# Moving low-part subtractions between GpSimd and VectorE in a four-layer graph network kernel

## What was changed

The low parts of count tiles 0 to 3 go from GpSimd to VectorE, placed between its row work, and ScalarE makes the high part of the first row tile ahead of that of the second count tile. In the opening, ScalarE makes the high parts of weight blocks 0 to 2 before the square root, as each block lands; GpSimd makes their low parts; VectorE makes only that of block 3, last, and takes the low part of transposed tile `t-4` after it has normalised tile `t`.

```diff
@@ GpSimd
+        for u in range(3):
+            wait(w_hi, u + 1)
+            gp.tensor_tensor(WL[:, u, :], RAW[:, u, :], f(WH[:, u, :]), ALU.subtract).then_inc(w_ready, 1)
...
-        for t in range(4):
-            wait(G["chi"], t + 1)
-            gp.tensor_tensor(CGL[:, t % 2, :], CG[:, t % 2, :], f(CGH[:, t % 2, :]), ALU.subtract).then_inc(G["clo"], 1)
@@ ScalarE
+        for u in range(3):
+            w_hi_of(u, 0, u, u)
         root(0)
-        for u in range(4):
-            w_hi_of(u, 0, u, u)
+        w_hi_of(3, 0, 3, 3)
         transposed(0)
...
         root(2, 0, 4)
         counts_hi(0)
+        rows_hi(0)
         counts_hi(1)
-        rows_hi(0)
         rows_hi(1)
@@ VectorE
             norm_stats(0, t, X[:, t, :])
-        normalise_rows(0, X, XN0)
-        for u in range(4):
-            v.wait_ge(w_hi, u + 1)
-            lo(WL[:, u, :], RAW[:, u, :], WH[:, u, :], w_ready)
-        transposed(0)
+        norm_root(0)
+        for t in range(NT):
+            v.tensor_scalar(XN0[:, t, :], X[:, t, :], mv[:, t, 0:1], rstd[:, t:t + 1],
+                            ALU.subtract, ALU.mult).then_inc(LN["xn"], 1)
+            if t >= 4:
+                transposed(0, t0=t - 4, t1=t - 3)
+        transposed(0, t0=4, t1=NT)
+        v.wait_ge(w_hi, 4)
+        v.wait_ge(w_ready, 3)
+        lo(WL[:, 3, :], RAW[:, 3, :], WH[:, 3, :], w_ready)
...
             rows_of(1)
             rows_lo(0)
+            counts_lo(0)
             rows_of(2)
             rows_lo(1)
+            counts_lo(1)
             rows_of(3)
             rows_lo(2)
             rows_lo(3)
             add_tiles(4, NT, before + 12, counts_between)
+            counts_lo(2)
             norm_root(2, 4, NT)
             for t in range(4, NT):
                 rows_of(t)
                 if t == 5:
+                    counts_lo(3)
                     diagonal(4)
...
         for t in range(4):
             row_sum(t)
-        v.wait_ge(G["clo"], 4)
         for t in range(4, NT):
             counts_lo(t)
```

## The program it belongs to

```python
def _L0_gnn_ref(x, edge_index, Wq, bq, Wk, bk, Wv, bv):
    q = x @ Wq + bq
    k = x @ Wk + bk
    v = x @ Wv + bv
    ...
def _L1_gnn_ref(feat, W1, b1, W2, b2, eps, src, dst):
    neigh = jax.ops.segment_sum(feat[src], dst, num_segments=feat.shape[0])
    rst = (1.0 + eps[0]) * feat + neigh
    h = jnp.maximum(rst @ W1 + b1, 0.0)
    h = h @ W2 + b2
    return h + feat
...
x = x + _L0_gnn_ref(_layernorm(x), edge_index, ...)
x = x + _L0_ffn_ref(_layernorm(x)[None], ...)[0]
x = x + _L1_gnn_ref(_layernorm(x), L1_gnn_W1, ..., src, dst)
x = x + _L1_ffn_ref(_layernorm(x)[None], ...)[0]
```

## The kernel as it stood

| | |
|---|---|
| median of 3 runs (lowest to highest) | 1010.56 us (1010.51 to 1011.77) |
| profiled execution: its own time / its span | 1006.06 us / 1004.0 us |
| TensorE matmul busy | 829.0 us (83%) |
| VectorE busy | 739.8 us (74%) |
| ScalarE busy | 489.9 us (49%) |
| GpSimd busy | 363.6 us (36%) |
| chain that ended last | PE 53%, DVE 34%, issue 5%, ACT 4%, DMA 3%, POOL 1% |

### Its profile

One profiled execution on the slowest core, in us unless ns is written; L12 is line 12 of the kernel. 1 busy time (PEld: TensorE's weight loads), 2 busy tenths in 40 slices (PEclk: granted clock), 3 DMA queues, 4 the chain that ended last, 5 costly groups with the idle time before them and its releaser, 6 DMA issues.

```text
span 1004.0 us, 13429 instructions
## 1 busy us (share of the span) xinstructions
PE 829.0 (83%) x4363; PEld 650.7 (65%) x4363; DVE 739.8 (74%) x1474; ACT 489.9 (49%) x889; POOL 363.6 (36%) x243
## 2 busy tenths in 40 slices
PE   2998999988738997699999798899999978566980
PEld 2776785367517886578888576677777766345760
DVE  8898988977985545993327578787787776897548
ACT  3257776445453454224031566566566555553440
POOL 1000000000214553324341466866866666604430
PEclk9999999999867999799999999999999989967995
DMA  5010000082433446332112400200100410472334
GB/s 173 22 34 1 1 1 1 1 293 75 155 111 104 137 148 240 137 117 73 53 43 88 112 1 22 53 11 22 32 1 22 146 44 1 148 261 84 126 119 165
DMA packets 56018, 84.78 MB, mean 84 GB/s; under 512 B 9056, under 2 KB 31840, under 8 KB 55568
## 3 DMA queue, kind: packets, MB, share of 16 engines
q1 hardware_dynamic: 49872, 64.01, 19.6%
q0 software_dynamic: 6080, 19.93, 5.9%
HBM read 57.18 MB, written 22.54 MB: 79 GB/s over the span
## 4 chain that ended last, share of the span: by engine, by line
PE 53%; DVE 34%; issue 5%; ACT 4%; DMA 3%; POOL 1%; DVEq 0%; SPq 0%; POOLq 0%; ACTq 0%
PE PS L340 34%; DVE neg_max L1673 4%; PE PS L2121 3%; PE PS L2136 3%; DVE APL L1049 3%; PE PS L2135 3%; PE PS L2110 3%; DVE late_columns L1240 2%; PE PS L1792 2%; DVE stats L1057 2%; PE PS L1959 2%; DVE early_columns L1240 1%; DMA YT<-expert_rows 1%; DVE XN L1747 1%; DVE stats L1537 1%
## 5 line engine op out<-in xcount | busy, mean ns | idle before, releaser
L670 POOL TENSOR_SCALAR AP__209<-AP__209,rden 128x1024 f32<-128x1024 f32 x64 | 181.9, 2846 | 86.5 <-DVE rden L1678 85.5
L702 ACT ACTIVATE APH<-PS 128x512 fp32r<-128x512 f32 x128 | 72.0, 598 | 70.0 <-PE PS L2121 45.7
L1673 DVE TENSOR_REDUCE neg_max<-PS 128x1 f32<-128x1024 f32 x64 | 78.2, 1222 | 34.8 <-PE PS L2110 33.9
L1049 DVE TENSOR_TENSOR APL<-PS,APH 128x512 fp32r<-128x512 f32 x128 | 83.0, 679 | 23.9 <-ACT APH L702 23.6
L635 POOL MEMSET b<- 72x1024 f32 x1 | 1.0, 952 | 245.5 <-DVE neg_max L1258 245.5
L340 PE MATMUL PS<-XTH,WH 128*128 128x512 f32 x224 | 79.5, 401 | 4.7 <-DVE XTL L1049 3.5
L2121 PE MATMUL PS<-ident,AP__209 128*128 128x128 f32 x512 | 71.5, 281 | 13.0 <-DVE APL L1049 12.3
L2121 PEld LDWEIGHTS PS<-ident,AP__209 128*128 128x128 f32 x512 | 59.3, 143 | 30.0 <-issue 17.3
L340 PE MATMUL PS<-XTL,WH 128*128 128x512 f32 x224 | 77.0, 390 | 0.0
L340 PE MATMUL PS<-XTH,WL 128*128 128x512 f32 x224 | 76.9, 390 | 0.0
L988 ACT ACTIVATE AP__209<-PS,neg_max 128x1024 f32<-128x1024 f32 x64 | 71.4, 1116 | 7.7 <-DVE neg_max L1673 7.0
(11 more groups left out here) (324 smaller groups left out, 2318.7 us busy)
## 6 DMA issues: line engine op xcount, KB each, us to landing
YT<-expert_rows SPq DMA_DIRECT2D x12, 512.0 KB, 7.4
counts<-CT SPq DMA_DIRECT2D x8, 512.0 KB, 4.8
W1R<-in_L_ffn_w SPq DMA_DIRECT2D x8, 512.0 KB, 5.1
W2R<-in_L_ffn_w SPq DMA_DIRECT2D x8, 512.0 KB, 5.2
normalised<-XN SPq DMA_DIRECT2D x2, 2048.0 KB, 7.5
CG<-counts SPq DMA_DIRECT2D x8, 512.0 KB, 3.7
RAW<-in_L_gnn_W SPq DMA_DIRECT2D x16, 256.0 KB, 2.8
W1R<-in_L_ffn_W SPq DMA_DIRECT2D x8, 512.0 KB, 6.9
```

The costliest lines, as they stand in the source:

```text
L670: gp.tensor_scalar(AP_[:, i % 4, :], AP_[:, i % 4, :], rden[:, i % 4:i % 4 + 1], None, ALU.mult).then_inc(B["norm"], 1)
L702: act.activation(dst, src, Copy, **kw).then_inc(s, 1)
L1049: v.tensor_tensor(dst, src, f(hi), ALU.subtract).then_inc(s, 1)
L1673: v.tensor_reduce(out=neg_max[:, i % 4:i % 4 + 1], in_=banks(2 * (i % 2)), axis=X_AXIS, op=ALU.max, negate=True).then_inc(B["mx"], 1)
```

## Forecast, written ahead of the run

The prediction took a chain of waits through TensorE and VectorE to bound the kernel, with VectorE's order setting when TensorE's long stretches begin. Its sum was 1010.6 - 2.5 - 1.7 = 1006.4 us, range 1004.2 to 1008.6.

## Timing with the edit

Change in run time: -0.98%.

| | before | after |
|---|---|---|
| median of 4 runs each (lowest to highest) | 1010.53 us (1008.22 to 1011.77) | 998.76 us (996.78 to 1000.89) |
| profiled execution: its own time / its span | 1006.06 / 1004.0 us | 996.78 / 995.0 us |
| TensorE, VectorE, ScalarE, GpSimd busy | 829.0, 739.8, 489.9, 363.6 us | 825.0, 734.5, 491.5, 356.9 us |

The medians differ by 11.8 us. The ratio is 0.9902 with a 95% interval of 0.9876 to 0.9927: about 10 us less, where 4.2 were forecast. The spans of the two traces differ by 9.0 us, and the traces say where most of that went.

What follows compares the result with a forecast made beforehand.

Steps and rivals of the forecast that it cites:

- The opening's term (2.5 us): Opening: with low weight parts moved off VectorE, TensorE's projections start about 2.5 us earlier, near 24.4 instead of 26.94.
- The fear: Opening: GpSimd's three subtractions stall VectorE's statistics and square-root steps; with the fifth tile no earlier, about 1011 us.
- The third layer's term (1.7 us): Third layer: TensorE's fifth count tile, at 435.56 before, starts 1.7 us earlier, and TensorE is busy from there on.
- the first stall: Third layer: two VectorE stalls, about 4 us, vanish, one 1.22 us subtraction enters; TensorE's start moves from 410.84 to about 408.
- The step that failed: Third layer: VectorE gains some 7.5 us, pays 4.9; TensorE may wait about a microsecond at the third and fifth count tiles.
- The sum: Whole kernel: 1010.6 less 2.5 for the opening and 1.7 for the third layer gives 1006.4 us.

## Afterwards

### Why the prediction was wrong in size and right in direction

**Main cause.** The forecast was 4.2 us less, 2.5 from the opening and 1.7 from the third layer; measured were 10 us less in the first comparison, 8.6 in a second one and 7.2 with a few spare transposes added. Half or more of that, 5.1 us, comes from two waits of TensorE for VectorE that became shorter, and both are seen at their place. In the opening the projections of queries and keys begin at 24.60 us instead of 26.94. In the third layer the stretch from the variances of the first four row tiles to the first ReLU takes 56.7 us instead of 59.5, because VectorE no longer stands still while GpSimd subtracts. The second point was shown directly: when GpSimd was given four subtractions of spare data in the changed kernel, which nothing on VectorE or TensorE waited for, two normalised tiles took 2.58 us again instead of 1.00, a low row part 2.38 instead of 0.69, and the stretch took 62.3 us. The opening's edit by itself gave 3.6 us less than before (interval 2.0 to 5.3), the third layer's by itself 3.3 less (1.6 to 5.0).

The Trainium skill, page "SBUF — State Buffer", section "Who interferes with whom", says that a VectorE instruction with two inputs in SBUF contends with a GpSimd instruction that reads SBUF, that a tensor_scalar in a mode that uses both ports contends with GpSimd too, and that the later one stands still until the earlier has ended. The traces agree: the low part (two inputs) and the normalising (a tensor_scalar) are held to the end of GpSimd's subtraction, 2.83 and 3.03 us against 0.69 and 1.00, while a statistics instruction, with one input, keeps its 0.66 us under GpSimd's subtractions in the opening.

**The opening's term (2.5 us) held.** It measured 2.34. The forecast did not see a table load of 1.28 us that ScalarE now needs between the copies and the square root, which puts the first normalised tile at 15.85 instead of 15.24; the interleaved transposed tiles paid for it. The fear that GpSimd's three subtractions in the opening would hold up VectorE's statistics did not come true: they take 0.66 us as before.

**The third layer's term (1.7 us) was mis-sized; it is 2.8.** The mechanism was right, and the first stall was put at nearly the right size: TensorE's sum over neighbours starts 4.61 us after the variances instead of 7.23, 2.6 us sooner, where 2.8 were forecast. The step that failed was that TensorE would then wait about a microsecond for the third count tile and again for the fifth, because the four subtractions that VectorE took over lie ahead of them. At the third tile it waited some 0.15 us: the low part ended at 417.56 and the tile began at 417.71, 5.59 us after the second tile, where a tile without a wait takes 5.44 at the clock's upper level. At the fifth it did not wait: the low part ended at 428.29 and the tile began at 428.68. So the fifth tile begins 29.3 us after the variances instead of 31.95, 2.7 us sooner. VectorE, free of four stalls of 7.7 us together, kept just ahead in spite of the 4.9 us that it took over. With the spare subtractions on GpSimd two waits appeared at exactly these tiles, 1.23 and 1.02 us.

A part of the missing wait at the third tile is the clock. After the start of the sum TensorE's granted clock stayed at 0.50, its lower level, for about 5.4 us in the changed kernel and 4.2 us before, and TensorE reached its second tile 8.12 us after the first instead of 7.58. Half a microsecond sooner, it would have waited for about 0.7 us at the third tile; that is an estimate from these figures.

**The sum failed too.** It took everything after the two places as unchanged, to 2.2 us either side of the forecast. The profiled execution of the kernel before took 1006.06 us where the median was 1010.56, so a larger spread stood in the numbers at hand. Later executions of the kernel before had medians of 1008.84 us (25 of them) and 1007.25 us (17), so the median that the forecast started from was also on the high side. In eight traces the stages that no edit touched took 913.5 to 923.8 us, and for the very same changed kernel 913.7 in one trace and 919.2 in another. TensorE's mean granted clock goes with it: from 913.5 us at 0.941 to 923.8 us at 0.931 seven of the eight traces are in order, and only that of 919.2 us, at 0.930, is not. One such place is the first expert products of the second layer, where the clock rose some 3 us sooner after the same start in the trace of the change, and 1.4 us came from that. Two others lie in the fourth layer, where the clock fell to its lower level twice in the kernel before and not in the changed one, about 1 us each.

**What stays open.** The first comparison gave 11.8 us between medians, the later one on one chip 8.2, and the change with a filled pause 6.6; by the ratios it is 10, 8.6 and 7.2. So by the ratios 2 to 5 us lie outside the two places. Of these, 0.7 us are seen in every trace: at two places in the first and the second layer VectorE stood still 0.36 us longer in all three traces with the old opening and in none of the five with the new one, at instructions that no edit touches. What makes these pauses was not found. The other 1.4 to 4 us fit the stretches at the clock's lower level in stages that the change does not touch, but why they should come out better on average with the change than without was not found; chance is not ruled out. The shorter stretch of first expert products, for one, is not the new opening's: with the third layer's edit alone it was as short. The one explanation that was tried, a higher clock at the start of the projections, was not borne out: with TensorE's pauses in the old opening filled by spare transposes the projections began at the upper level and the time stayed the same, ratio 1.0001 (0.9986 to 1.0017).

### What to carry to other kernels

Before work goes to GpSimd because VectorE is the busier engine, look at what VectorE runs at that moment: four subtractions of 1.2 us on VectorE cost less than the same four on GpSimd, because each of those held VectorE for 1.5 to 2.1 us (a pair of 3.03 and one of 3.08 against 1.00, a low part of 2.83 against 0.69, a diagonal of 1.80 against 0.33). Under instructions that are not held, as the statistics in the opening here, GpSimd's work cost VectorE nothing to speak of. And when a profiled execution and the median differ by 4 us, the range of a forecast should reach at least that far to either side; here even that would have ended at 1002.4 us, above the 998.76 measured.

### What the runs showed of the hardware that was not expected

A GpSimd subtraction of spare data holds VectorE too, not only one whose result is awaited: two normalised tiles took 2.58 us instead of 1.00, and the stretch from the variances to the first ReLU grew by 5.6 us.

The same program's span varied from 994.9 to 1000.6 us with identical instructions, and the mean granted clock with it: 0.943, 0.941, 0.936, 0.934 and 0.930 at 994.9, 995.0, 997.9, 998.5 and 1000.6 us. In the kernel before the link is looser: among 25 executions on one chip, 1003.9 and 1009.3 us both have 0.935.

Copies ahead of a square root on ScalarE cost a second table load of 1.28 us at 13.42, where before the load at 0.75 was the only one needed until then.

VectorE stood still for 0.29 us with nothing to wait for ahead of one instruction (at 232.27 in the kernel before) in all three traces with the old opening, and in none of the five with the new one, although that instruction and those around it are the same.
